# Query projection of the second attention, computed for two batches in one matmul group instead of one

## The chip, the cores and the metric

The kernel runs on one core of a Trainium2 chip, in one launch. The metric is the device time of one execution in microseconds (us), the median of several runs. The kernel before took 1522.57 us, median of 3 runs (1521.68 to 1523.81).

## What is computed

Two layers over x (4 batches, 256 rows, 512 columns), each a cross attention and a gated feed-forward layer, each added to x behind a tanh gate. All is float32; each product is made of three passes (hi times hi, hi times lo, lo times hi) of operands split into a rounded part "hi" and a rest "lo". The change concerns only the second attention:

```
q = rmsnorm((layernorm(x) @ q_proj_w.T) per head) * q_norm_w      # 32 heads of 128, 256 rows a batch
k = rmsnorm((ctx @ k_proj_w.T) per head) * k_norm_w               # 8 kv heads, 64 context rows a batch
v = ctx @ v_proj_w.T
attn = softmax(q @ k.T / sqrt(128) + mask)                        # 4 query heads share a kv head
x = x + tanh(g) * (attn @ v, heads side by side) @ o_proj_w.T
```

## The kernel before

Every engine has a program written out by hand (block.tensor, block.scalar, block.vector, block.gpsimd, block.sync), and they meet only at semaphores: `.then_inc(s, 1)` signals, `wait_ge(s, n)` waits. Within an engine everything runs in the order of the program. There is no planner.

The second attention runs over 8 groups (a kv head with its 4 query heads), each of 4 units (a batch). `jj` counts pairs of groups (0 to 3), `i` the 8 units of such a pair (`UNITS1`), `nth(jj, i)` all 32. A unit works on three units at once, in `pe_unit1`, `ac_unit1`, `ve_unit1` and `po_unit1`:

- for unit i: TensorE transposes the normalized probabilities (`pe_p1T`, L1559), ScalarE and VectorE split them (`ac_p1T`, L1734; `ve_p1T`, L1925), and TensorE multiplies them with v times Wo, 128 rows at a time (`pe_o1` with c = 0 and 1, L1586); VectorE adds each to x (`ve_add1`, L1966).
- for unit i + 1: the rest of the softmax. VectorE takes the row maximum (`ve_log_max`, L1947), GpSimd subtracts it (`po_log_sub`, L2122), ScalarE takes exp (`ac_exp1`, L1765), VectorE sums and inverts (`ve_rec1`, L1952), GpSimd multiplies (`po_norm1`, L2128).
- for unit i + 2: the scores in two halves of two heads (`pe_s1` with part 0 and 1, L1541). A matmul's columns are the keys and the unit's own queries, so that the q row's square sum comes with the scores. ScalarE copies one part (`ac_cross`, L1759), VectorE takes the square sums and adds the other part (`ve_s1`, L1936 and L1939) and after the second half gives the variance (L1942); GpSimd raises it to -1/2, multiplies, and adds the mask (`po_rms` L2104, `po_log_rms` L2112, `po_log_mask` L2118).
- for unit i + 3: q, in two parts of two heads (`pe_q1` with part 0 in bank_a and part 1 in bank_b, L517 through `project`), 24 matmuls of 256 columns each. ScalarE makes q hi and twice q hi (L1721, L1725), VectorE q lo (L1919).
- v times Wo of the group after (`pe_vw`, L1575), two quarters a unit, all in one PSUM bank: each waits until VectorE has taken the lo part of the one before (`ac_vw` L1745, `ve_vw` L1960).

The order on TensorE in a unit is `pe_p1T(i)`, `pe_s1(i+2, 0)`, `pe_vw`, `pe_q1(i+3, 0)`, `pe_o1(i, 0)`, `pe_s1(i+2, 1)`, `pe_vw`, `pe_o1(i, 1)`, `pe_q1(i+3, 1)`. VectorE begins each unit with `ve_log_max(i+1)` and then `ve_p1T(i)`. `pe_o1(i, 0)` waits for `ve_p1T(i)`, `pe_o1(i, 1)` for the add of `pe_o1(i, 0)`, `pe_s1(i+2, 1)` for `ve_s1(i+2, 0)`.

Some units have more. Weight chunks of 128x1024 are split by ScalarE (L807) and GpSimd (L1085): wk in unit 0, wq (`ac_wq1`, `po_wq1`) in units 0, 1, 4, 5, wo (`ac_wo1`) in units 1, 2, 5, 6, wv in unit 3. Ahead of the second `pe_o1`, TensorE projects v in units 1 and 5 (`pe_v1`, 12 matmuls of 256 columns) and k in unit 2 (`pe_krow`, 24 of 256 columns), and transposes k in units 4 and 6 (`pe_kT`). `po_unit1` of unit 0 runs `po_log_sub`, the wk split, `po_norm1`, the wq split, and then the chain from `po_rms` on; unit 4 does so without wk. In units 2 and 6 the wo split stands ahead of `po_norm1`.

`pe_attn1` starts the pipeline (layer norm of the last two batches among q, scores and v times Wo of the first units), `pe_tail1` and `pe_tail1_ffn` end it. SyncE loads the weights into a ring of four slots.

Of the kernel before, what the change touches and what calls it, by code (L numbers as in the profile page):

```python
# [2377 lines left out]
```

## Time and profile before

| | |
|---|---|
| median of 3 runs | 1522.57 us |
| profiled execution: time, span | 1521.96 us, 1519.9 us |
| TensorE busy (matmuls, weight loads) | 1503.8 us, 1325.0 us |
| VectorE, ScalarE, GpSimd busy | 1054.2, 801.3, 516.8 us |
| matmuls of `pe_q1` | 1536 of 256 columns |

The time of an execution is its span (first to last instruction) and 2.1 us around it. The attention of the second layer lies between about 930 and 1372 us of the span. An engine's busy time is what its instructions took; matmuls overlap, so the time from start to start of two matmuls counts, which is shorter than the duration of one.

### The profile page before, as it was taken

What the parts mean: (1) busy time and instruction counts of PE and PEld (TensorE: products, weight loads), DVE (VectorE), ACT (ScalarE), POOL (GpSimd) and SP (SyncE); (2) the same over time, 40 slices, a digit from 0 to 9 for tenths busy, and PEclk for the clock granted to TensorE, in tenths of its full rate; (3) what the DMA queues carried; (4) which work ended last, traced back from release to release, by engine and by line L of the source; (5) the groups of instructions that cost most, each with busy time, mean ns of one, the idle gap of its engine ahead of it and who ended that gap; (6) DMA issues with size and microseconds to landing.
All of it is one profiled execution on the core that took longest, in us unless ns stands there. A gap on an engine that the chain in (4) does not pass through costs nothing.

```text
span 1519.9 us, 23310 instructions
## 1 busy us (share of the span) xinstructions
PE 1503.8 (99%) x8624; PEld 1325.0 (87%) x8624; DVE 1054.2 (69%) x2268; ACT 801.3 (53%) x1622; POOL 516.8 (34%) x397
## 2 busy tenths in 40 slices
PE   9999999999999999999999999999999999999999
PEld 8888888888888888888878888899999999987887
DVE  4787778867789677887841515888888788884233
ACT  6554455544455445554533334656656666665443
POOL 4121111211112111111344445767766775640000
PEclk9999999999999999999999999999999999999999
DMA  6000100001000000000133244111111210003332
GB/s 193 25 17 26 42 29 28 15 26 31 29 29 28 15 18 26 28 22 14 30 104 104 83 118 125 43 42 56 56 43 42 70 43 22 18 16 72 73 73 90
DMA packets 102489, 74.63 MB, mean 49 GB/s; under 512 B 33904, under 2 KB 89200, under 8 KB 102384
## 3 DMA queue, kind: packets, MB, share of 16 engines
q1 hardware_dynamic: 102384, 73.23, 16.6%
q8 instruction: 65, 1.06, 0.3%
q14 instruction: 40, 0.33, 0.1%
HBM read 71.12 MB, written 2.10 MB: 48 GB/s over the span
## 4 chain that ended last, share of the span: by engine, by line
PE 93%; DVE 3%; POOL 1%; ACT 1%; issue 1%; DMA 0%; POOLq 0%; DVEq 0%; ACTq 0%
PE bank_a L517 20%; PE bank_s L517 8%; PE bank_b L517 8%; PE bank_s L562 7%; PE bank_t L1586 6%; PE bank_b L626 6%; PE bank_t L626 6%; PE bank_t L1222 5%; PE bank_t L517 4%; PE bank_s L1541 4%; PE bank_t L599 3%; PE bank_t L1575 3%; PE bank_s L613 2%; PE bank_s L611 2%; PE bank_s L610 2%; PE bank_s L599 2%
## 5 line engine op out<-in xcount | busy, mean ns | idle before, releaser
L1112 POOL TENSOR_TENSOR prob<-prob,ones 128x256 f32<-128x256 f32 x64 | 39.3, 614 | 579.8 <-ACT prob L831 579.8
L517 PE MATMUL bank_a<-xT_hi,wq_hi 128*128 128x256 f32 (+1 forms) x504 | 168.9, 335 | 0.3 <-DVE qT_lo L967 0.2
L517 PE MATMUL bank_a<-xT_hi,wq_lo 128*128 128x256 f32 (+1 forms) x504 | 168.9, 335 | 0.0
L517 PE MATMUL bank_a<-xT_lo,wq_hi 128*128 128x256 f32 (+1 forms) x504 | 168.8, 335 | 0.0
L957 DVE TENSOR_REDUCE nmax<-bank_s 128x1 f32<-128x320 f32 x256 | 115.6, 485 | 71.2 <-PE bank_s L562 71.2
L831 ACT ACTIVATE prob<-bank_s,nmax 128x320 f32<-128x320 f32 x256 | 133.9, 535 | 27.2 <-DVE nmax L957 27.2
L886 ACT ACTIVATE oT_hi<-bank_s 128x512 fp32r<-128x512 f32 x62 | 37.1, 598 | 142.9 <-PE bank_s L613 142.9
L517 PEld LDWEIGHTS bank_a<-xT_hi,wq_hi 128*128 128x128 f32 x504 | 95.4, 189 | 12.1 <-issue 0.9
L517 PEld LDWEIGHTS bank_a<-xT_lo,wq_hi 128*128 128x128 f32 x504 | 95.5, 189 | 11.0
L517 PEld LDWEIGHTS bank_a<-xT_hi,wq_lo 128*128 128x128 f32 x504 | 95.5, 189 | 9.7
L985 DVE SCALAR_TENSOR_TENSOR x_sb<-bank_b,gain,x_sb 128x512 f32<-128x512 f32 x128 | 94.9, 741 | 0.4 <-PE bank_b L626 0.3
L985 DVE SCALAR_TENSOR_TENSOR x_sb<-bank_t,gain,x_sb 128x512 f32<-128x512 f32 x128 | 94.9, 741 | 0.0
L1960 DVE TENSOR_TENSOR vw_lo<-bank_t,vw_hi 64x512 fp32r<-64x512 f32 x128 | 87.4, 683 | 2.0
L517 PE MATMUL bank_s<-xT_hi,gu_hi 128*128 128x512 f32 (+1 forms) x224 | 86.2, 386 | 1.9 <-DVE xT_lo L496 1.9
L1317 ACT ACTIVATE h_hi<-h 128x512 fp32r<-128x512 f32 x49 | 31.0, 632 | 105.5 <-DVE h L1367 54.3
L517 PE MATMUL bank_s<-xT_lo,gu_hi 128*128 128x512 f32 (+1 forms) x224 | 86.0, 385 | 0.0
L1000 DVE TENSOR_TENSOR oT_lo<-bank_s,oT_hi 128x512 fp32r<-128x512 f32 x62 | 42.9, 691 | 60.5 <-ACT oT_hi L886 60.5
L1085 POOL TENSOR_TENSOR gu_lo<-stage,gu_hi 128x1024 fp32r<-128x1024 f32 x22 | 52.8, 2398 | 90.2 <-ACT gu_hi L1294 90.2
L1745 ACT ACTIVATE vw_hi<-bank_t 64x512 fp32r<-64x512 f32 x128 | 75.7, 591 | 13.4 <-PE bank_t L1575 11.3
L992 DVE TENSOR_TENSOR pT_lo<-bank_t,pT_hi 128x512 fp32r<-128x512 f32 x124 | 80.0, 685 | 1.9
L1085 POOL TENSOR_TENSOR wq_lo<-stage,wq_hi 128x1024 fp32r<-128x1024 f32 x32 | 76.9, 2405 | 12.5 <-ACT wq_hi L807 12.3
L882 ACT ACTIVATE pT_hi<-bank_s 128x512 fp32r<-128x512 f32 x62 | 37.1, 598 | 83.1 <-PE bank_s L599 83.1
(339 smaller groups left out, 4876.8 us busy)
## 6 DMA issues: line engine op xcount, KB each, us to landing
stage<-in_wq SPq DMA_DIRECT2D x16, 512.0 KB, 3.9
stage<-in_wo SPq DMA_DIRECT2D x16, 512.0 KB, 3.4
stage<-in_wq1T SPq DMA_DIRECT2D x16, 512.0 KB, 3.6
stage<-in_wo1T SPq DMA_DIRECT2D x16, 512.0 KB, 3.6
...
```

What stands on the lines that cost most here:

```text
L517: mm = pe.matmul(out_ap, a(c), b(c), start=first and c == chunks[0] and n == 0, stop=last and c == chunks[-1] and n == len(passes) - 1)
L562: mm = pe.matmul(bank_s[j % 2][:, 0:KVL0], q[:, s, q0:q0 + P], kk[:, b, :], start=n == 0, stop=n == 2)
L599: mm = pe.transpose(pT_bank_of(i, step, last)[:, j * P:(j + 1) * P], pT_chunk(i, j, c), ident[:, :])
L626: mm = pe.matmul(wo_bank[c][:, :], o[:, q0:q0 + P], w[:, par, hh, :], start=n == 0, stop=n == 2)
L831: ac.activation(prob[:, i % 2, j, 0:KVL0], bank_s[j % 2][:, 0:KVL0], ACT.Exp, bias=nmax[:, j:j + 1], accum_out=rsum[:, i % 2, j:j + 1]).th ...
L957: ve.tensor_reduce(nmax[:, j:j + 1], bank_s[j % 2][:, 0:KVL0], AX_X, ALU.max, negate=True).then_inc(a_max, 1)
L985: ve.scalar_tensor_tensor(out=x_sb[:, t, :], in0=wo_bank[c][:, :], scalar=gain[:, i % 2, j:j + 1], in1=x_sb[:, t, :], op0=ALU.mult, op1=AL ...
L992: ve.tensor_tensor(pT_lo[:, c, :], bank[:, :], f32(pT_hi[:, c, :]), ALU.subtract).then_inc(a_tlo, 1)
L1085: po.tensor_tensor(dst, src, f32(hi), ALU.subtract).then_inc(done, 1)
L1222: mm = pe.matmul(ffn_acc[n][q][:, :], t[h][:, par, q * P:(q + 1) * P], t[w][:, par, :], start=f == 0 and k == 0, stop=f == nf - 1 and k == ...
L1586: mm = pe.matmul(o1_bank[:, :], p[:, hp, c * P:(c + 1) * P], w[:, i // 2 % 2, i % 2, hp, :], start=hp == 0 and k == 0, stop=hp == 1 and k ...
L1960: ve.tensor_tensor(vw_lo[rows, a, b, c, :], w1_bank[rows, :], f32(vw_hi[rows, a, b, c, :]), ALU.subtract).then_inc(b_wlo, 1)
```

## The change

`pe_q1` no longer takes one unit and two heads, but a pair of units p (two neighbouring batches of one group) and one head h: a job of 12 matmuls of 512 columns, both batches at once. There are 64 jobs (16 pairs, 4 heads); even heads go to bank_a, odd ones to bank_b, and a job waits until VectorE has read the job two before it. q1T_hi, q1T_2hi and q1T_lo are twice as long, and `pe_s1` takes its batch's half. The jobs for heads 0 to 2 of the next pair stand at the end of odd units; that for head 3 stands in even units, behind `pe_s1(i+2, 0)` and ahead of `pe_vw`. On ScalarE and VectorE the evacuations stand in the same places; in even units `ac_exp1` and `ve_rec1` of unit i + 1 are moved ahead of that of head 3, and this ahead of the evacuations of `pe_vw`. GpSimd's and SyncE's programs are as before. The start and the tail are reordered to match. The transposed odd probabilities of the tail go to the buffer of wv instead of that of wk, and ln_out, ad_row and tgad share memory with buffers of the attention.

```
-        def pe_q1(pe, jj, i, part):
-
-            b = i % BATCH
-            if b == 0:
-                pe.wait_ge(b_wq_lo, group(jj, i) * 2 + part + 1)
-            for hh in range(2):
-                mm = project(pe, (bank_a, bank_b)[part][:, hh * SEQ:(hh + 1) * SEQ],
-                             (lambda k: wq1_hi[:, part, k, hh * HD:(hh + 1) * HD],
-                              lambda k: wq1_lo[:, part, k, hh * HD:(hh + 1) * HD]),
-                             (lambda k: xT_hi[:, k, b * SEQ:(b + 1) * SEQ], lambda k: xT_lo[:, k, b * SEQ:(b + 1) * SEQ]))
-            mm.then_inc(b_q, 1)
+        def job(p, h):
+            return GH1 * p + h + 1
+
+        def pe_q1(pe, p, h):
+
+            g, part, hh, n = p // 2, h // 2, h % 2, job(p, h)
+            pe.wait_ge(b_wq_lo, g * 2 + part + 1)
+            if n > 2:
+                pe.wait_ge(b_qlo, n - 2)
+            cols = slice(p % 2 * 2 * SEQ, (p % 2 + 1) * 2 * SEQ)
+            project(pe, (bank_a, bank_b)[hh][:, :],
+                    (lambda k: wq1_hi[:, part, k, hh * HD:(hh + 1) * HD],
+                     lambda k: wq1_lo[:, part, k, hh * HD:(hh + 1) * HD]),
+                    (lambda k: xT_hi[:, k, cols], lambda k: xT_lo[:, k, cols])).then_inc(b_q, 1)
 
...
-            pe.wait_ge(b_qlo, n + 1)
-            pe.wait_ge(b_q2, n + 1)
+            done = job(nth(jj, i) // 2, 2 * part + 1)
+            pe.wait_ge(b_qlo, done)
+            pe.wait_ge(b_q2, done)
             for h in (2 * part, 2 * part + 1):
                 for c in range(TB):
-                    for lo, q in enumerate((q1T_hi, q1T_lo)):
-                        mm = pe.matmul(s1_block(i, h, c), q[:, h, c * P:(c + 1) * P], kq_moving(i, h, c, lo),
+                    rows = slice(i % 2 * SEQ + c * P, i % 2 * SEQ + (c + 1) * P)
+                    for lo, q in enumerate((q1T_hi[:, h, :], q1T_lo[:, h, :])):
+                        mm = pe.matmul(s1_block(i, h, c), q[:, rows], kq_moving(i, h, c, lo),
                                        start=lo == 0, stop=lo == 1)
...
-        p1T_odd = tuple(t[:, :, :, :].rearrange("p w c n -> p w (c n)")[:, :, 0:SEQ] for t in (wk1_hi, wk1_lo))
+        p1T_odd = tuple(t[:, :, :, :].rearrange("p w c n -> p w (c n)")[:, :, 0:SEQ] for t in (wv1_hi, wv1_lo))
...
         def pe_unit1(pe, jj, i, last):
-            ahead2, ahead3 = not (last and i + 2 >= UNITS1), not (last and i + 3 >= UNITS1)
+            ahead2, odd, p = not (last and i + 2 >= UNITS1), i % 2, (nth(jj, i) + 3) // 2
             pe_p1T(pe, jj, i, last)
             if ahead2:
                 pe_s1(pe, jj, i + 2, 0)
+            if not odd:
+                pe_q1(pe, p, 3)
+            if ahead2:
                 pe_vw(pe, jj, i // 2 + 1, i % 2 * 2)
-            if ahead3:
-                pe_q1(pe, jj, i + 3, 0)
             pe_o1(pe, jj, i, 0)
             if ahead2:
                 pe_s1(pe, jj, i + 2, 1)
...
                 if i in KT_UNITS:
                     pe_kT(pe, jj + 1, KT_UNITS.index(i), t1_bank)
             pe_o1(pe, jj, i, 1)
-            if ahead3:
-                pe_q1(pe, jj, i + 3, 1)
+            if odd:
+                for h in range(3):
+                    pe_q1(pe, p, h)
 
         def pe_tail1(pe, jj):
 
             pe_p1T(pe, jj, 4, True)
             pe_s1(pe, jj, 6, 0)
+            pe_q1(pe, 4 * jj + 3, 3)
             pe_vw(pe, jj, 3, 0)
-            pe_q1(pe, jj, 7, 0)
             pe_s1(pe, jj, 6, 1)
             pe_p1T(pe, jj, 5, True)
             pe_o1(pe, jj, 4, 0)
             pe_vw(pe, jj, 3, 1)
             pe_s1(pe, jj, 7, 0)
             pe_o1(pe, jj, 4, 1)
-            pe_q1(pe, jj, 7, 1)
             pe_o1(pe, jj, 5, 0, p1T_odd)
             pe_vw(pe, jj, 3, 2)
             pe_s1(pe, jj, 7, 1)
...
-            pe_q1(pe, 0, 0, 0)
+            pe_q1(pe, 0, 0)
             pe.wait_ge(F[0]["x"], NT)
-            pe_q1(pe, 0, 0, 1)
+            pe_q1(pe, 0, 1)
             pe.wait_ge(b_krs, 1)
             pe_kT(pe, 0, 0, kv1_bank)
             pe_kT(pe, 0, 1, bank_s[1])
             pe_vw(pe, 0, 0, 0, first=True)
-            pe_ln(pe, 2, 2, ln2_banks)
+            pe_q1(pe, 0, 2)
             pe.wait_ge(b_klo, 2)
             pe_s1(pe, 0, 0, 0, first=True)
-            pe_q1(pe, 0, 1, 0)
+            pe_q1(pe, 0, 3)
             pe_vw(pe, 0, 0, 1)
+            pe_ln(pe, 2, 2, ln2_banks)
             pe_s1(pe, 0, 0, 1)
-            pe_q1(pe, 0, 1, 1)
+            pe_vw(pe, 0, 0, 2)
             pe.wait_ge(l_lo, 2 * NT + 6)
             pe_ln(pe, 2, 3, ln2_banks)
-            pe_vw(pe, 0, 0, 2)
             pe_s1(pe, 0, 1, 0)
-            pe_q1(pe, 0, 2, 0)
+            pe_vw(pe, 0, 0, 3)
+            pe.wait_ge(l_lo, 3 * NT)
+            pe_q1(pe, 1, 0)
             pe_s1(pe, 0, 1, 1)
-            pe_vw(pe, 0, 0, 3)
-            pe_q1(pe, 0, 2, 1)
-            pe.wait_ge(l_lo, 3 * NT)
+            pe_q1(pe, 1, 1)
+            pe_q1(pe, 1, 2)
...
-        def ac_q1_hi(ac, jj, i, part):
-            src = (bank_a, bank_b)[part][:, :].rearrange("p (h n) -> p h n", h=2)
-            ac.wait_ge(b_q, 2 * nth(jj, i) + part + 1)
-            ac.activation(q1T_hi[:, 2 * part:2 * part + 2, :], src, ACT.Copy).then_inc(b_qhi, 1)
-
-        def ac_q1_twice(ac, jj, i, part):
-            ac.wait_ge(b_qhi, 2 * nth(jj, i) + part + 1)
-            ac.activation(q1T_2hi[:, 2 * part:2 * part + 2, :], f32(q1T_hi[:, 2 * part:2 * part + 2, :]), ACT.Copy,
-                          scale=2.0).then_inc(b_q2, 1)
-
-        def ac_q1(ac, jj, i, part):
-            ac_q1_hi(ac, jj, i, part)
-            ac_q1_twice(ac, jj, i, part)
+        def ac_q1(ac, p, h):
+            n = job(p, h)
+            ac.wait_ge(b_q, n)
+            ac.activation(q1T_hi[:, h, :], (bank_a, bank_b)[h % 2][:, :], ACT.Copy).then_inc(b_qhi, 1)
+            ac.wait_ge(b_qhi, n)
+            ac.activation(q1T_2hi[:, h, :], f32(q1T_hi[:, h, :]), ACT.Copy, scale=2.0).then_inc(b_q2, 1)
...
-                ac.wait_ge(b_q, 16 * jj + 8 * (n - 1) + 6 + part + 1)
+                ac.wait_ge(b_q, job(2 * (2 * jj + n) - 1, 2 * part + 1))
...
             ac_p1T(ac, jj, i)
             if ahead2:
                 ac_cross(ac, jj, i + 2, 0)
+            if not odd:
+                ac_exp1(ac, jj, i + 1)
+                ac_q1(ac, p, 3)
...
                 ac_vw(ac, jj, i // 2 + 1, i % 2 * 2)
-            if not (last and i + 1 >= UNITS1):
-                ac_exp1(ac, jj, i + 1)
-            if ahead3:
-                ac_q1(ac, jj, i + 3, 0)
+            if odd:
+                if not (last and i + 1 >= UNITS1):
+                    ac_exp1(ac, jj, i + 1)
             if i % BATCH == 0 and more:
...
-            if ahead3:
-                ac_q1(ac, jj, i + 3, 1)
+            if odd:
+                for h in range(3):
+                    ac_q1(ac, p, h)
...
-        def ve_q1(ve, jj, i, part):
-            ve.wait_ge(b_qhi, 2 * nth(jj, i) + part + 1)
-            ve.tensor_tensor(q1T_lo[:, 2 * part:2 * part + 2, :],
-                             (bank_a, bank_b)[part][:, :].rearrange("p (h n) -> p h n", h=2),
-                             f32(q1T_hi[:, 2 * part:2 * part + 2, :]), ALU.subtract).then_inc(b_qlo, 1)
+        def ve_q1(ve, p, h):
+            ve.wait_ge(b_qhi, job(p, h))
+            ve.tensor_tensor(q1T_lo[:, h, :], (bank_a, bank_b)[h % 2][:, :], f32(q1T_hi[:, h, :]), ALU.subtract).then_inc(b_qlo, 1)
...
         def ve_unit1(ve, jj, i, last):
-            ahead2, ahead3 = not (last and i + 2 >= UNITS1), not (last and i + 3 >= UNITS1)
+            ahead2, odd, p = not (last and i + 2 >= UNITS1), i % 2, (nth(jj, i) + 3) // 2
             if not (last and i + 1 >= UNITS1):
                 ve_log_max(ve, jj, i + 1)
             ve_p1T(ve, jj, i)
             if ahead2:
                 ve_s1(ve, jj, i + 2, 0)
+            if not odd:
+                ve_rec1(ve, jj, i + 1)
+                ve_q1(ve, p, 3)
+            if ahead2:
                 ve_vw(ve, jj, i // 2 + 1, i % 2 * 2)
-            if not (last and i + 1 >= UNITS1):
-                ve_rec1(ve, jj, i + 1)
-            if ahead3:
-                ve_q1(ve, jj, i + 3, 0)
+            if odd:
+                if not (last and i + 1 >= UNITS1):
+                    ve_rec1(ve, jj, i + 1)
             ve_add1(ve, jj, i, 0)
             if ahead2:
                 ve_s1(ve, jj, i + 2, 1)
...
             ve_add1(ve, jj, i, 1)
-            if ahead3:
-                ve_q1(ve, jj, i + 3, 1)
+            if odd:
+                for h in range(3):
+                    ve_q1(ve, p, h)
```

## Rows read from the trace of the kernel before

**Rows 1.** The page: busy time by engine, and the granted clock in 40 slices.
```profile
PE 1503.8 (99%) x8624; PEld 1325.0 (87%) x8624; DVE 1054.2 (69%) x2268; ACT 801.3 (53%) x1622; POOL 516.8 (34%) x397
...
PEclk9999999999999999999999999999999999999999
```

**Rows 2.** Busy time in windows: eight units, from a pe_p1T to that eight units on.
```profile
1123.42:1227.56 104.14, 104.14 (x742) 97.89 (x741) 87.41 (x257) 64.80 (x114) 73.60 (x52) 1.00 0.16 47
```

**Rows 3.** Groups by line and form, whole span: pe_q1's matmuls, and the first layer's.
```profile
L517 PE MATMUL bank_a<-xT_hi,wq_hi 128*128 128x512 f32 x248 | 96.7, 390 | 0.3 <-DVE qT_lo L967 0.2
...
L517 PE MATMUL bank_a<-xT_hi,wq_hi 128*128 128x256 f32 x256 | 72.3, 282 | 0.0
```

**Rows 4.** Timeline of PE, feed-forward layer: first and last of 20 successive 512-column matmuls.
```profile
759.81 0.39 PE L517 MATMUL bank_s<-xT_lo,gu_hi 128*128 128x512 f32 x1
...
764.11 0.39 PE L517 MATMUL bank_s<-xT_hi,gu_lo 128*128 128x512 f32 x1
```

**Rows 5.** Chain of waits: start, us, what; from the end of a second scores half.
```profile
1118.65 0.69 PE bank_t L1575 x3
1119.34 1.37 PE bank_t L1586 x6
1120.71 2.87 PE bank_b L517 x24
1123.59 0.44 PE bank_t L1559 x4
1124.02 0.96 PE bank_s L1541 x8
1124.98 0.69 PE bank_t L1575 x3
1125.68 2.87 PE bank_a L517 x24
```

**Rows 6.** Timelines of ACT, DVE and POOL in the same stretch.
```profile
1118.68 0.38 ACT L1759 ACTIVATE logit<-bank_s 128x256 f32<-128x256 f32 x1 [1.08 <-PE bank_s L1541]
...
1120.40 0.16 DVE L1942 TENSOR_SCALAR q_var<-q_ss 128x8 f32<-128x8 f32 x1
...
1120.64 1.65 POOL L2104 TENSOR_TENSOR q_rms<-q_var,neg_half 128x8 f32<-128x8 f32 x1 [2.05 <-DVE q_var L1942]
...
1123.57 1.29 POOL L2118 TENSOR_TENSOR logit<-logit,mask_sb 128x512 f32<-128x512 f32 x1
...
1124.90 0.69 DVE L1947 TENSOR_REDUCE mx<-logit 128x8 f32<-128x512 f32 x1
1125.50 0.68 DVE L1925 TENSOR_TENSOR p1T_lo<-bank_t,p1T_hi 128x512 fp32r<-128x512 f32 x1
```

**Rows 7.** Groups by line, 1071 to 1174 us: busy us, mean ns, idle before.
```profile
L1960 DVE TENSOR_TENSOR vw_lo<-bank_t,vw_hi 64x512 fp32r<-64x512 f32 x32 | 21.9, 683 | 0.5
L1745 ACT ACTIVATE vw_hi<-bank_t 64x512 fp32r<-64x512 f32 x32 | 18.9, 592 | 3.0 <-PE bank_t L1575 2.5
...
L1966 DVE SCALAR_TENSOR_TENSOR x_sb<-bank_t,tg,x_sb 128x512 f32<-128x512 f32 x16 | 11.9, 744 | 0.1
...
L1725 ACT ACTIVATE kq<-kq 128x512 fp32r<-128x512 f32 x16 | 10.1, 634 | 0.5
L1085 POOL TENSOR_TENSOR wq_lo<-stage,wq_hi 128x1024 fp32r<-128x1024 f32 x4 | 9.6, 2410 | 0.1
...
L2128 POOL TENSOR_TENSOR prob1n<-prob,rinv 128x512 f32<-128x512 f32 x8 | 8.4, 1046 | 10.5 <-DVE rinv L1954 10.5
...
L1952 DVE TENSOR_REDUCE sum<-prob 128x8 f32<-128x512 f32 x8 | 5.5, 687 | 0.2
...
L1765 ACT ACTIVATE prob<-logit 128x512 f32<-128x512 f32 x8 | 5.1, 632 | 0.2
L1721 ACT ACTIVATE kq<-bank_a 128x512 fp32r<-128x512 f32 x8 | 4.8, 598 | 3.5 <-PE bank_a L517 3.5
...
L807 ACT ACTIVATE wq_hi<-stage 128x1024 fp32r<-128x1024 f32 x4 | 4.2, 1050 | 0.0
```

More of the change, by code:

```diff
@@ L182, in flamingo_two_layers @@
         p1T_lo = sb(r1, "p1T_lo", [P, 2, SEQ], F32R)
+        wk1_hi = sb(r1, "wk1_hi", [P, 2, KC, HD], F32R)
+        wk1_lo = sb(r1, "wk1_lo", [P, 2, KC, HD], F32R)
         q_ss = sb(r1, "q_ss", [P, TB, GH1])
@@ L192, in flamingo_two_layers @@
         r1.close()
+        WQ1, WO1, WKV1, V1, KR = 4 * KC * HD * 2, 2 * GH1 * DM, 4 * KC * HD, 4 * 3 * CTX, 8 * HD
+        r2 = ExitStack()
+        sb(r2, "behind_rows", [P, 2 * VW + K1 + 3 * Q1 + 4 * L1 + WQ1 + WO1 + WKV1 + V1 + KR])
+        ad_row = sb(r2, "ad_row", [P, DM])
+        tgad = sb(r2, "tgad", [P, DM])
+        ln_out = sb(r2, "ln_out", [P, 4, DM])
+        r2.close()
         def bank(name):
@@ L1884, in ac_attn1 @@
             ac.wait_ge(F[0]["x"], NT)
-            ac_q1(ac, 0, 0, 0)
-            ac_q1(ac, 0, 0, 1)
+            ac_q1(ac, 0, 0)
+            ac_q1(ac, 0, 1)
             ac_kT(ac, 0, 0, kv1_bank)
@@ L1889, in ac_attn1 @@
             ac_vw(ac, 0, 0, 0)
+            ac_q1(ac, 0, 2)
+            ac_cross(ac, 0, 0, 0, first=True)
+            ac_q1(ac, 0, 3)
+            ac_vw(ac, 0, 0, 1)
             ac_ln(ac, 2, 2, ln2_banks)
-            ac_cross(ac, 0, 0, 0, first=True)
-            ac_q1(ac, 0, 1, 0)
-            ac_vw(ac, 0, 0, 1)
             ac_cross(ac, 0, 0, 1)
-            ac_q1(ac, 0, 1, 1)
+            ac_vw(ac, 0, 0, 2)
             ac_ln(ac, 2, 3, ln2_banks)
-            ac_vw(ac, 0, 0, 2)
             ac_cross(ac, 0, 1, 0, first=True)
+            ac_vw(ac, 0, 0, 3)
             ac_exp1(ac, 0, 0, first=True)
-            ac_q1(ac, 0, 2, 0)
+            ac_q1(ac, 1, 0)
             ac_cross(ac, 0, 1, 1)
-            ac_vw(ac, 0, 0, 3)
-            ac_q1(ac, 0, 2, 1)
+            ac_q1(ac, 1, 1)
+            ac_q1(ac, 1, 2)
             for jj in range(KV1 // 2 - 1):
@@ L1993, in ve_unit1 @@
         def ve_unit1(ve, jj, i, last):
-            ahead2, ahead3 = not (last and i + 2 >= UNITS1), not (last and i + 3 >= UNITS1)
+            ahead2, odd, p = not (last and i + 2 >= UNITS1), i % 2, (nth(jj, i) + 3) // 2
             if not (last and i + 1 >= UNITS1):
@@ L2030, in ve_tail1 @@
             ve_rec1(ve, jj, 5)
+            ve_q1(ve, 4 * jj + 3, 3)
             ve_vw(ve, jj, 3, 0)
-            ve_q1(ve, jj, 7, 0)
             ve_s1(ve, jj, 6, 1)
@@ L2069, in ve_attn1 @@
             ve_knorm(ve, 0)
-            ve_q1(ve, 0, 0, 0)
+            ve_q1(ve, 0, 0)
             ve_ln_norm(ve, 2, 2)
-            ve_q1(ve, 0, 0, 1)
+            ve_q1(ve, 0, 1)
             ve_kT(ve, 0, 0, kv1_bank)
@@ L2075, in ve_attn1 @@
             ve_vw(ve, 0, 0, 0)
-            ve_ln_lo(ve, 2, 2, ln2_banks)
+            ve_q1(ve, 0, 2)
             ve_s1(ve, 0, 0, 0)
             ve_ln_stats(ve, 2, 3, lambda t: x_after[2](ve, t))
-            ve_q1(ve, 0, 1, 0)
+            ve_q1(ve, 0, 3)
             ve_vw(ve, 0, 0, 1)
+            ve_ln_lo(ve, 2, 2, ln2_banks)
             ve_s1(ve, 0, 0, 1)
             ve_ln_norm(ve, 2, 3)
-            ve_q1(ve, 0, 1, 1)
+            ve_vw(ve, 0, 0, 2)
             ve_ln_lo(ve, 2, 3, ln2_banks)
-            ve_vw(ve, 0, 0, 2)
             ve_log_max(ve, 0, 0)
             ve_s1(ve, 0, 1, 0)
+            ve_vw(ve, 0, 0, 3)
             ve_rec1(ve, 0, 0)
-            ve_q1(ve, 0, 2, 0)
+            ve_q1(ve, 1, 0)
             ve_s1(ve, 0, 1, 1)
-            ve_vw(ve, 0, 0, 3)
-            ve_q1(ve, 0, 2, 1)
+            ve_q1(ve, 1, 1)
+            ve_q1(ve, 1, 2)
             for jj in range(KV1 // 2 - 1):
```

17 lines of the change are left out of this document (4 added, 13 removed).

## The prediction, made before the changed kernel was run

> **What bounds the kernel now.** I read the page first. TensorE is busy for 1503.8 of 1519.9 us at full granted clock in every slice; VectorE, at 69%, is next [rows 1]. Eight units of the second attention take 104.14 us, and TensorE is busy for all of it, VectorE for 87.4, GpSimd for 73.6, ScalarE for 64.8 [rows 2]. So matmuls saved there count in full, and any wait of TensorE counts in full. The groups by form show what the change works on: q's 1536 matmuls of 256 columns, and the first layer's of 512 [rows 3]. Their durations overlap, so I take starts. Then I follow one unit in the chain of waits and in the timelines of the other engines, because TensorE never waits in it only as long as each hand-over is covered by other matmuls. The reader is to look at how much cover each has.
>
> **The matmuls.** A part of two heads, 24 matmuls of 256 columns, takes 2.87 us [rows 5], 0.1196 each. Twenty successive matmuls of 512 columns start within 4.30 us, so 19 steps of 0.2263 [rows 4]; a job of 12 takes 2.72. The other end: six of pe_o1 take 1.37 to 1.39 [rows 5], 0.23 each, or 2.78 a job. 64 parts of 2.87 become 64 jobs, so the gain is 64 x 0.15 = 9.6 us, or 64 x 0.09 = 5.8. I take 9.6, as rows 4 are of the same helper and moving operand. The Trainium skill ("TensorE: Matmul & The Clock Gate", "Wait — 56ns, not 53.3ns?") has matmuls start N / 2.4 GHz plus 2.5 ns apart. By that, a part would take 2.62 us, a job 2.59, and the gain would be 2 us. Here the rows disagree: a halved count saves 2 x 0.1196 - 0.2263 = 0.013 us for each matmul gone, five times that.
>
> **The cover that goes.** The second half of the scores of unit i + 2 ends at 1118.65 [rows 5]. ScalarE's copy starts at 1118.68, VectorE reaches the variance at 1120.40, GpSimd works from 1120.64 to 1124.86, VectorE takes the maximum at 1124.90 and p1T_lo, which stands behind it, from 1125.50 to 1126.18 [rows 6]. pe_o1(i+1, 0) waits for the last. The chain takes 7.53 us. TensorE covers it with pe_vw, pe_o1, q, pe_p1T, scores, pe_vw, q: 0.69 + 1.37 + 2.87 + 0.44 + 0.96 + 0.69 + 2.87 = 9.89 [rows 5], 2.4 to spare. From an odd unit to an even one the three new jobs cover it amply. But from an even unit i to the odd one neither q part is left: head 3 runs ahead of the second scores half. The cover is 0.69 + 1.37 + 0.44 + 0.96 + 0.69 = 4.15. TensorE must stand still for 7.53 - 4.15 = 3.4 us in each pair.
>
> **One pair, step by step.** Let t = 0 at the start of head 0's job, with durations from [rows 5 to 7]: exp 0.63, the subtraction and the normalizing product 1.05, a split 1.05 on ScalarE and 2.41 on GpSimd [rows 7]. The three jobs end at 8.16; the wait of head 2's for head 0's lo part costs nothing, as this is out at 0.17 + 2.72 + 0.60 + 0.69 = 4.2, ahead of 5.44. Even unit: pe_p1T and scores to 9.56, head 3 to 12.28, pe_vw 12.97, pe_o1 14.36, scores 15.31. VectorE: head 2's lo at 9.6, maximum 10.2, p1T_lo 10.8, square sums and add (some 1.3) 12.1; GpSimd's subtraction and exp end at 12.0, sum and reciprocal at 13.0. Head 3 is out at 13.7 (0.17 + 0.60 + 0.69, or ScalarE's second copy 0.63), in time for the scores at 14.36. Then ScalarE's vw_hi (2 x 0.6) from 13.7, VectorE's vw_lo (2 x 0.7) to 15.75: the second pe_vw waits 0.45 us for the bank. The add (0.74) ends at 16.5, pe_o1(i, 1) runs to 17.9, the variance is out at 17.9. In a unit where ScalarE has a wk or wo split (1.05) ahead of vw_hi, all this is 1.05 later: TensorE has waited 1.5, its unit ends at 19.0, the variance is out at 18.9. GpSimd's 4.2, the maximum and p1T_lo (1.35) bring pe_o1(i+1, 0) to 23.4 or 24.5; TensorE is there at 20.0 or 21.1: 3.4 again. Behind it VectorE has square sums, vw_lo, sum and reciprocal (0.96), add: the second pe_vw waits 0.3, pe_o1(i+1, 1) is allowed 4.35 us after the first starts and TensorE is there after 3.4: 1.0 more, unless pe_v1 (1.43) lies between.
>
> **The four kinds of pair.** Units 6 and 7 (wo split): 1.5 + 3.4 + 0.3 + 1.0 = 6.2. Units 0 and 1: GpSimd has wk (2.41), the normalizing product (1.05) and wq (2.41) in a row from 14.8, and reaches the power only at 20.7, not 18.9; pe_o1 starts at 26.2, waits 5.1; with pe_v1: 1.5 + 5.1 + 0.3 = 6.9. Units 4 and 5: wq ends at 18.4, pe_o1 starts at 23.8; on the way pe_p1T(5) waits for the k transpose's lo part behind vw_lo on VectorE, 2.4, then 1.2: 0.45 + 2.4 + 1.2 + 0.3 = 4.4. Units 2 and 3: pe_krow gives 2.87 us of cover, but the k power stands in front of the mask on GpSimd; pe_o1 starts at 26.1 against 23.5: 1.4 + 2.6 + 0.3 + 1.0 = 5.3. Together 22.8 for eight units, three times 68.4. The last four full units have neither wk nor krow: 4.6 + 6.2 = 10.8.
>
> **Start, tail, the rest.** In the start, pe_ln of batch 3 now has only a pe_vw between it and the scores on which VectorE's norm waits; I estimate 1.4 us from the same durations, in the tail 1.3 (the sixth unit's probabilities lose one part of cover). The ends are 0 and 6 for both together. The tail's other buffer and the shared memory add no instruction and cost 0; that goes as long as wk is read before the layer norm writes there, which the order of the programs has. DMAs are the same in number and queue and more spread, 47 GB/s before [rows 2]. Evacuations keep their size and count (64 x 512 columns either way), 0.
>
> **Sum.** 68.4 + 10.8 + 2.7 - 9.6 = +72.3 us on the profiled execution's 1521.96 (0.6 under the median): 1594.
>
> **Rivals.**
> (a) Only the chain's stalls appear, because the vw bank and the add are handed over faster than my queueing has them: 3 x (5.1 + 2.6 + 3.6 + 3.4) + 2 x 3.4 - 9.6 = +41, 1564. For it: VectorE overlaps starts, 0.60 apart for instructions of 0.68 [rows 6]. Against: I have used these starts. 8%.
> (b) On the other side: TensorE stays covered and only the matmuls' gain is left, 1522 - 9.6 = 1512. Its place is pe_o1 of odd units. It decides where the chain from scores to p1T_lo is below 4.15 us. For it: VectorE has 17 us free in eight units [rows 2]. Against: GpSimd's three passes alone are 4.2, and nothing in their program changes. 4%, with 1% at the middle (no change, where the stalls just eat 9.6).
> (c) The clock. All slices show full clock [rows 1], and no row shows a wait as long as those here. If the granted clock fell to half in each stall and stayed so to the odd unit's end, its 4.4 us of matmuls would double: 15 x 4.4 = 66 us at most; half that, 1627. The Trainium skill (same page, "HAM oscillation — how this bites in real kernels") says that long enough gaps put TensorE back to the lower level. 7%, as most stalls here are short beside the work around them.
> (d) That the change doesn't do what it says: the jobs run as 256 columns. The diff rules it out but for 1%; it would be 1604.
>
> **Chances and range.** The forecast has 79%; its own range is 1572 to 1616 (each of fifteen pairs 1.4 us off, matmul gain 5.8 to 9.6, start and tail 0 to 6). With the nearer parts of (a) and (c) I give 1567 to 1618. A measurement of this kernel tells 0.2% (3 us) from no change. Slower by more 0.95, within 0.01, faster 0.04.
>
> **What would show it.** q's groups at L517 with 768 matmuls of 512 columns and none of 256, 0.226 us apart. In PE's waits, pe_o1's group (L1586) on VectorE's p1T_lo, near 3.4 us and once per pair, 5 in unit 1; smaller waits of pe_vw (L1575) on vw_lo and of pe_o1 on x. On VectorE the maximum waits for GpSimd's mask in odd units only. Eight units take 104.1 + 22.8 - 2.4 = 124.5 us. It would be wrong if pe_o1 of odd units starts without waiting, if the maximum waits elsewhere, or if the clock row falls under 1.

## The result, and the profile of the changed kernel

The changed kernel takes 1604.92 us (median of 4 runs, 1603.84 to 1608.14) beside 1522.28 us for the kernel before in the same session: a ratio of 1.0543, 95% interval 1.0531 to 1.0556, or 82.6 us more. The profiled execution took 1604.17 us, its span 1602.3 us. The forecast was 1594.0 with a range of 1567 to 1618.

The page of the changed kernel, the rows that answer to [rows 1]:
```profile
PE 1524.2 (95%) x7856; PEld 1296.4 (81%) x7856; DVE 1064.0 (66%) x2268; ACT 805.1 (50%) x1622; POOL 515.1 (32%) x397
...
PEclk9999999999999999999999999999999999899999
```
768 matmuls have gone, yet TensorE is busy 20.4 us longer and stands still for 78 us (1602.3 - 1524.2) where it was 16. The matmuls that are left would need 1503.8 - 9.6 = 1494.2 us at the pace of the kernel before, so 30 us are matmuls that ran slower than there, and 62 us are new waits: 62 + 30 - 9.6 = 82. The other engines execute as many instructions as before. Nearly all of it is in the second attention; busy time by unit shows it, for eight units from a pe_p1T on, the ones that answer to [rows 2]. Columns: window, length, PE, PEld, DVE, ACT and POOL busy (instructions), granted clock, DMA share, GB/s.
```profile
1095.64:1106.43 10.79, 9.56 (x52) 7.91 (x50) 8.37 (x28) 8.50 (x14) 5.22 (x4) 1.00 0.04 13
1106.43:1129.08 22.65, 18.00 (x88) 14.90 (x86) 15.67 (x37) 9.27 (x16) 16.30 (x11) 0.92 0.29 88
1129.08:1142.69 13.61, 12.38 (x75) 10.75 (x74) 9.58 (x31) 8.52 (x15) 7.12 (x5) 1.00 0.12 39
1142.69:1161.37 18.68, 16.49 (x75) 13.62 (x75) 12.56 (x35) 7.65 (x13) 10.74 (x8) 0.91 0.10 29
1161.37:1173.63 12.26, 9.86 (x53) 8.05 (x52) 10.71 (x32) 8.03 (x14) 6.31 (x5) 1.00 0.06 14
1173.63:1191.72 18.09, 17.72 (x87) 14.75 (x87) 12.68 (x34) 9.17 (x16) 12.94 (x9) 0.91 0.23 80
1191.72:1204.30 12.58, 9.83 (x54) 8.06 (x52) 10.10 (x32) 8.00 (x14) 6.25 (x5) 1.00 0.13 42
1204.30:1221.93 17.63, 15.53 (x75) 12.37 (x76) 10.79 (x32) 6.83 (x12) 8.22 (x7) 1.00 0.00 1
...
sum 126.29, PE 109.36 PEld 90.40 DVE 90.44 ACT 65.97 POOL 73.10; mean PE 13.67 PEld 11.30 DVE 11.31 ACT 8.25 POOL 9.14
```
Eight units take 126.29 us where they took 104.14. TensorE idles 16.9 of them, and is busy for 109.36 where 104.14 less the gain of sixteen jobs, 16 x 0.15, or 101.7, would do. The odd units hold the three jobs and most of the loss; in three of four the granted clock is below 1.

TensorE's waits in the changed kernel. Columns: what waited, who released it, us in total, times, longest.
```profile
PE bank_t L1596 <- DVE p1T_lo L1929: 27.7, 14, 3.2
PE bank_t L1585 <- DVE vw_lo L1964: 18.5, 19, 1.4
PE bank_t L1569 <- DVE kq L1992: 10.8, 6, 2.1
PE bank_t L1596 <- DVE x_sb L1970: 3.8, 4, 1.5
```
The first is pe_o1 of odd units waiting for p1T_lo, 14 times: once in each pair. The second is pe_vw on its bank, the third pe_p1T on k's transposes, which share its bank, the fourth pe_o1's second half on the add.

On VectorE the maximum waits for GpSimd's mask in the four odd units of these eight, 1.6 to 2.1 us each, and in no even one.

The chain of waits through the worst of them, in unit 1 (start, us, what), to hold against [rows 5] and [rows 6]:
```profile
1102.26 2.38 POOL wk_lo L1090
1104.63 1.00 POOL prob1n L2136
1105.63 2.36 POOL wq_lo L1090
...
1108.11 1.66 POOL q_rms L2112
...
1109.83 1.05 POOL logit L2120
...
1110.95 1.27 POOL logit L2126
...
1112.25 0.69 DVE mx L1951
1112.93 0.61 DVE p1T_lo L1929
...
1113.59 2.93 PE bank_t L1596 x6
```
GpSimd does a split of wk, the product for prob1n and a split of wq in a row, reaches the power only at 1108.11, and everything behind it is serial up to TensorE. Six matmuls of pe_o1 then take 2.93 us, where [rows 5] has 1.37. The timeline shows why:
```profile
1113.59 0.80 PE L1596 MATMUL bank_t<-vw_hi,p1T_hi 128*128 128x512 f32 x1 [3.23 <-DVE p1T_lo L1929]
1114.18 0.63 PE L1596 MATMUL bank_t<-vw_lo,p1T_hi 128*128 128x512 f32 x1
...
1115.88 0.63 PE L1596 MATMUL bank_t<-vw_hi,p1T_lo 128*128 128x512 f32 x1
```
They start 0.43 us apart instead of 0.23. The granted clock of this stretch (1113.59 to 1116.20) is 0.50, the lower of its two levels, 1.2 GHz, after a wait of 3.23 us and one of 1.42 shortly before.

### The profile page after: what moved, and what is told of

Same layout as the page of the kernel before. It is cut to its first block, busy times and chain, and to the rows that moved or that the text cites. A ratio compares the mean times of both kernels' runs of the same rounds, so it can differ in the third digit from the quotient of the medians.

```text
span 1602.3 us, 21835 instructions
## 1 busy us (share of the span) xinstructions
PE 1524.2 (95%) x7856; PEld 1296.4 (81%) x7856; DVE 1064.0 (66%) x2268; ACT 805.1 (50%) x1622; POOL 515.1 (32%) x397
## 3 DMA queue, kind: packets, MB, share of 16 engines
q1 hardware_dynamic: 102384, 73.23, 15.5%
## 4 chain that ended last, share of the span: by engine, by line
PE 81%; POOL 7%; DVE 5%; issue 3%; ACT 3%; DMA 0%; POOLq 0%; DVEq 0%; ACTq 0%
PE bank_a L522 19%; PE bank_s L522 8%; PE bank_s L567 7%; PE bank_b L522 6%; PE bank_b L631 5%; PE bank_t L631 5%; PE bank_t L1227 4%; PE bank_t L522 4%; PE bank_t L1596 4%; PE bank_t L604 3%; PE bank_s L616 2%; PE bank_s L618 2%; PE bank_s L615 2%; PE bank_s L604 2%; PE bank_s L1551 2%
## 5 line engine op out<-in xcount | busy, mean ns | idle before, releaser
L522 PE MATMUL bank_a<-xT_hi,wq_hi 128*128 128x512 f32 x376 | 146.5, 390 | 0.3 <-DVE qT_lo L972 0.2
L522 PE MATMUL bank_a<-xT_hi,wq_lo 128*128 128x512 f32 x376 | 146.4, 389 | 0.0
L522 PE MATMUL bank_a<-xT_lo,wq_hi 128*128 128x512 f32 x376 | 146.3, 389 | 0.0
L1090 POOL TENSOR_TENSOR wo_lo<-stage,wo_hi 128x1024 fp32r<-128x1024 f32 x32 | 76.7, 2399 | 25.8 <-ACT wo_hi L812 25.8
L1596 PE MATMUL bank_t<-vw_hi,p1T_hi 128*128 128x512 f32 x120 | 54.9, 458 | 30.1 <-DVE p1T_lo L1929 27.7
L522 PEld LDWEIGHTS bank_a<-xT_hi,wq_hi 128*128 128x128 f32 x376 | 70.6, 188 | 15.8 <-issue 0.9
L522 PEld LDWEIGHTS bank_a<-xT_lo,wq_hi 128*128 128x128 f32 x376 | 70.6, 188 | 14.8
L522 PEld LDWEIGHTS bank_a<-xT_hi,wq_lo 128*128 128x128 f32 x376 | 70.6, 188 | 14.8
```

Source lines behind the costliest of these rows:

```text
L522: mm = pe.matmul(out_ap, a(c), b(c), start=first and c == chunks[0] and n == 0, stop=last and c == chunks[-1] and n == len(passes) - 1)
L1090: po.tensor_tensor(dst, src, f32(hi), ALU.subtract).then_inc(done, 1)
L1596: mm = pe.matmul(o1_bank[:, :], p[:, hp, c * P:(c + 1) * P], w[:, i // 2 % 2, i % 2, hp, :], start=hp == 0 and k == 0, stop=hp == 1 and k ...
```

## The experiments

Two theories stood at the outset. Cover: q's jobs were what TensorE did while the scores' chain ran through ScalarE, VectorE and GpSimd, and with three jobs at the end of odd units that cover is at the wrong place. Rival: the loss is mostly the clock, or the load of GpSimd or VectorE as such, whatever the order. The expectations also name a queueing rival: head 3's eviction, which stands ahead of that of v times Wo, makes VectorE and ScalarE late. The kernel before was timed again beside each batch and had medians of 1521.99 to 1523.68 us; Four kernels ran once (one job in the middle, the two without the mask, v and wo first in the changed kernel); the other times are medians of four or five.

**One and two jobs back in the middle of odd units.** In TensorE's program (ScalarE's and VectorE's evictions move alike, behind exp and reciprocal), with K = 1 and K = 2:
```
             if odd:
+                for h in range(K):
+                    pe_q1(pe, p, h)
             pe_o1(pe, jj, i, 0)
...
-                for h in range(3):
+                for h in range(K, 3):
                     pe_q1(pe, p, h)
```


> Head 0's job is moved from the end of odd units into them, ahead of pe_o1(i, 0); the other jobs stay. Cover theory (TensorE stands still because the chain from the scores of an even unit to p1T_lo of the odd one, 7.5 us, is covered by 4.15 us only): the cover grows to 6.9 us, the 27.7 us of waits of pe_o1 for p1T_lo fall to 3 or less, the granted clock is back at 1.00 in most odd units, and the time is 1548 to 1560 us. Queueing rival (VectorE and ScalarE are late because head 3's evacuation stands ahead of that of pe_vw in even units): this is untouched, so p1T_lo comes as late as before against the scores and the time stays above 1590 us.

Measured, in a single run: 1571.68 us, 33 less than the changed kernel. The waits on p1T_lo fell from 27.7 to 2.5 us (5 of them), those on x_sb rose to 8.6. It missed its range, 1548 to 1560, on the high side.

> Heads 0 and 1 both stand in the middle of odd units, head 2 at their end, head 3 in even units. Cover theory: both directions have some 9.6 us of cover against a chain of 7.5 to 8.5, no pe_o1 waits for p1T_lo, the clock is 1.00 throughout; what is left is the wait of pe_vw for vw_lo in even units (0.5 to 1.5 us each, some 15 in all) and some 5 us in start and tail, against 9.6 us gained by the 512 columns: 1522 to 1538 us, near 1530. Queueing rival: above 1590 us.

Measured: 1553.51 us, ratio 1.0195 (1.0178 to 1.0212), 15.5 above the upper end of its range and far below the 1590 of the queueing rival. TensorE's busy time and waits of this kernel:
```profile
PE 1504.3 (97%) x7856; PEld 1286.8 (83%) x7856; DVE 1057.8 (68%) x2268; ACT 805.3 (52%) x1622; POOL 515.6 (33%) x397
...
PE bank_t L1585 <- DVE vw_lo L1969: 18.6, 19, 1.4
PE bank_t L1569 <- DVE kq L1997: 10.9, 6, 2.1
```
No wait on p1T_lo is left, and those on x_sb are back at 1.7 us. The place of two of the three jobs is therefore worth 51 of the 82.6 us. The profiled executions are 49 us apart: 29 are idle time of TensorE (78.1 and 48.9 us), the other 20 are matmuls that ran slower (busy 1524.2 and 1504.3 us), so less than two thirds of what the order costs is waiting itself. What is left was under-estimated in both expectations: the waits on kq, which neither had in its sum, stay though jobs stand ahead of them, and TensorE's busy time is still 10 us above the 1494.2.

**The clock by itself.** Twelve matmuls of 512 columns, whose result nobody reads, ahead of pe_o1 in odd units of the changed kernel:
```
+            if odd:
+                for _ in range(12):
+                    pe.matmul(bank_a[:, :], xT_hi[:, 0, 0:P], xT_hi[:, 0, 0:512], start=True, stop=True)
             pe_o1(pe, jj, i, 0)
```


> The changed kernel with 12 matmuls of 512 columns (2.7 us) on a free bank ahead of pe_o1(i, 0) in each odd unit, where TensorE stood still; nothing reads them. If the fallen clock costs time of its own, the mean granted clock goes from 0.986 to 0.998 or more and the time falls by 5 to 20 us, to 1584 to 1599. If the clock's price is hidden behind the other waits, the clock rises and the time stays within 3 us of 1604. If the place was not idle for want of work (the chain did not bind), the time rises by up to 14 x 2.7 = 38 us.

Measured: 1601.24 us, ratio 1.051 (1.0492 to 1.0527), mean clock 0.998 after 0.986 in the changed kernel.
```profile
PE bank_t L1596 <- DVE x_sb L1973: 4.6, 5, 1.5
PE bank_t L1596 <- DVE p1T_lo L1932: 2.5, 5, 0.5
```
The time lies 2.2 us above the range for a clock that costs time of its own, and within the 3 us of 1604 that were to mean a hidden price. That reading does not hold, as the expectation had left out that the filling is longer than the waits which it replaces: 38 us of useless work (14 x 2.72) went in, waits of 25.2 us on p1T_lo went out, 0.8 came in on x_sb, and the time fell by 3.7, so some 17 us of slowed matmuls went too. TensorE's busy time says nearly the same: 1524.2 + 38.1 would be due, and it is 1546.6, 15.7 less. This holds the clock's price and the slow restarts behind the waits that went, and this run doesn't part them; it is not all of the clock's price either, as the granted clock of unit 5 is still 0.92 here. Filling is no way to have it back, as the filling costs about what it saves.

**One pass of GpSimd's less in the chain**, in the changed kernel and in the one before. The add of the mask on the scores is left out:
```
-            po.tensor_tensor(l4, l4, m, ALU.add).then_inc(b_mask, 1)
...
-            po.tensor_tensor(logit[:, i % 2], logit[:, i % 2], wide(q_rms[:, :], CTX), ALU.mult).then_inc(b_log, 1)
+            po.tensor_tensor(logit[:, i % 2], logit[:, i % 2], wide(q_rms[:, :], CTX), ALU.mult).then_inc(b_mask, 1)
```


> The changed kernel without GpSimd's pass that adds the mask (a part of the computation left out; one pass of 1.29 us in each unit). Cover theory: this pass lies in the chain of each odd unit's wait, 14 waits fall by 1.35 us each, 19 us, and the clock falls less often, another 0 to 15: 1570 to 1585 us. Queueing rival: GpSimd has slack, the time stays above 1598 us.

Measured, in a single run: 1587.65 us, 17 less, 2.7 above its range and well below the 1598 of the queueing rival. The waits on p1T_lo fell from 27.7 us to 10.9, those on x_sb rose from 3.8 to 6.9:
```profile
PE bank_t L1596 <- DVE p1T_lo L1929: 10.9, 8, 1.9
PE bank_t L1596 <- DVE x_sb L1970: 6.9, 8, 1.5
```

> The kernel before without GpSimd's add of the mask on the scores (left out: that add). In it TensorE did not wait for this chain, so nothing is to come of it: 1520 to 1524 us. With the changed kernel the same edit gave 17 us. If GpSimd's load were part of the bound already in the kernel before, it would be 1510 or less.

Measured, in a single run: 1522.27 us beside 1522.95, no change, as expected, with GpSimd busy for 475.7 us instead of 516.8 [rows 1]. The same 1.3 us pass is free where the chain has cover and costs 17 us where it has none. GpSimd's load as such is not the bound of the kernel before.

**The order of v's and wo's matmuls.** In even units pe_vw stood ahead of head 3's job before the change; put back there (on ScalarE and VectorE too, where exp, sum and reciprocal also go back behind the eviction of v and wo), in the kernel with two jobs in the middle and in the changed kernel:
```
-            if not odd:
-                pe_q1(pe, p, 3)
             if ahead2:
                 pe_vw(pe, jj, i // 2 + 1, i % 2 * 2)
+            if not odd:
+                pe_q1(pe, p, 3)
```


> Head 0 and head 1 stand in the middle of odd units, head 2 at their end, head 3 in even units, and in even units the matmuls of v and wo stand ahead of head 3's job again, as they did before the change. Cover theory: in the run without this last edit TensorE waited 18.6 us in 19 waits for vw_lo. With pe_vw earlier its eviction chain on ScalarE and VectorE is also ahead of q's square and q_var, so pe_vw of the following odd unit finds its bank free: 18.6 us fall to under 4 us, about 1535 to 1541 us. The 10.9 us of waits on kq (the transposes of k) stay. Rival, that TensorE's time is set by VectorE's and GpSimd's total load rather than by the order: the waits move to x_sb and p1T_lo in even units, time stays 1548 to 1555 us.

Measured: 1544.08 us, ratio 1.014 (1.0123 to 1.0157), 9.4 less than with head 3 ahead: between the range of the expectation and that of its rival.
```profile
PE bank_s L1551 <- DVE q1T_lo L1930: 12.5, 15, 1.0
PE bank_t L1569 <- DVE kq L1997: 9.5, 6, 1.6
...
PE bank_t L1585 <- DVE vw_lo L1969: 0.6, 1, 0.6
```
The waits on vw_lo went as expected, but head 3's q1T_lo now comes too late for the second scores of the same unit, a wait that no expectation had.

> The changed kernel, three jobs at the end of odd units kept, with only this: in even units the matmuls of v and wo, and their work on ScalarE and VectorE, stand ahead of head 3's job. Cover theory: vw_lo's waits (18.5 us) nearly go, but p1T_lo's waits (27.7 us in 14), which come from the chain of three heads that have one cover less, stay or grow as the time saved on TensorE is waited out there: 1590 to 1603 us. Rival, that the order of v and wo caused both: p1T_lo's waits fall too, by half or more, and the time is under 1575 us.

Measured, in a single run: 1593.9 us, inside its range. The waits on p1T_lo are 30.9 us in 14 waits, those on q1T_lo 11.6 in 15, those on vw_lo 0.6 in one. So this order removes vw_lo's waits and not p1T_lo's: the queueing rival is right about the former and wrong about the latter.

**The wide matmuls by themselves.** The kernel with two jobs in the middle, each job as two halves of 256 columns into one bank:
```
+            for half in range(2):
+                at = (p % 2 * 2 + half) * SEQ
+                mm = project(pe, (bank_a, bank_b)[hh][:, half * SEQ:(half + 1) * SEQ],
...
+                             (lambda k: xT_hi[:, k, at:at + SEQ], lambda k: xT_lo[:, k, at:at + SEQ]))
+            mm.then_inc(b_q, 1)
```


> Same order as the run with two heads in the middle (1553.5 us), but each job is 24 matmuls of 256 columns into the two halves of its bank instead of 12 of 512. Tells the term of the wide matmuls by itself: 64 jobs by 2.87 - 2.72 = 0.15 us is 9.6 us if the weight loads and the pitch are as in the kernel before, so 1561 to 1565 us. If the wide matmuls bring only what lies beside no other wait, half of it: 1557 to 1560 us. If the wider matmuls lose through the clock what they gain in pitch, no difference: 1551 to 1555 us.

Measured: 1565.87 us, ratio 1.0277 (1.026 to 1.0295), 12.4 more than with 512 columns: 0.9 above the highest of the three expectations. By unit, the third even unit and the odd one behind it, in this kernel:
```profile
1146.18:1158.58 12.40, 10.02 (x66) 8.69 (x65) 10.75 (x32) 8.03 (x14) 7.67 (x7) 1.00 0.07 15
1158.58:1176.69 18.11, 18.11 (x122) 17.18 (x123) 11.91 (x34) 9.17 (x16) 12.57 (x9) 0.91 0.26 79
```
and in the one with 512 columns:
```profile
1139.78:1152.03 12.25, 9.83 (x54) 8.05 (x52) 10.80 (x33) 8.03 (x14) 7.81 (x7) 1.00 0.06 16
1152.03:1168.14 16.11, 16.11 (x87) 13.89 (x88) 11.95 (x34) 9.17 (x16) 12.42 (x9) 1.00 0.26 87
```
A unit with one job is 0.15 longer, as forecast, and a unit with three would be 0.45; this one is 2.0 longer, because its clock fell (0.91) and the other's did not, after nearly the same idle time in the unit ahead (2.38 and 2.42 us). So 9.6 us of the 12.4 fit the matmuls, and the rest fits the clock, which the same idle time takes down in one kernel and not in the other. Its four runs point the same way: at mean granted clocks of 0.994 and 0.998 this kernel took 1567.83 and 1563.67 us. No run holds the clock fixed.

**Looking for a better order.** Two more placements, and the transposes of k in units 3 and 7 instead of 4 and 6, so that jobs lie between them and the pe_p1T that needs their bank. First, with heads 0 and 1 still in the middle of odd units, no job in even units and heads 2 and 3 at the end of odd ones; v and wo, exp, sum and reciprocal stand as in the kernel before:
```
-            if not odd:
-                pe_q1(pe, p, 3)
...
-                for h in range(2, 3):
+                for h in range(2, 4):
                     pe_q1(pe, p, h)
```


> Even units have no job: heads 0 and 1 stand in the middle of odd units, heads 2 and 3 at their end (the start gives head 3 of the second pair too). Cover theory: no scores wait for a head 3 that was just projected (12.5 us in the run with v and wo ahead, 1544.1 us), and the second scores of an odd unit have the jobs of heads 2 and 3, 5.4 us, as their cover, while the 7.5 us chain for the even unit's p1T_lo has that and the scores and v's matmuls ahead, so p1T_lo's waits stay under 5 us. The transposes of k stay where they are, at the end of even units, and pe_p1T waits for them 9 to 18 us. Together 1529 to 1538 us. Rival: an even unit without a job is only 7 us of TensorE's work, less than GpSimd's 4.6 us of softmax plus 7 us of splits need there, so the waits on p1T_lo or prob1n come back with 15 us or more, and the time is over 1542 us.

Measured: 1570.15 us, ratio 1.0315 (1.0299 to 1.033), as the rival had it, though it named the wrong waits: 13.8 us are on kq, 8.4 on x_sb, 7.4 on p1T_lo and 0.8 on prob1n. Then the same with the transposes moved, and with them, on VectorE, the normalization of k to a place ahead of the first add of unit 3:
```
-        KROW_UNIT, KT_UNITS, V1_UNITS = 2, (4, 6), (1, 5)
+        KROW_UNIT, KT_UNITS, V1_UNITS = 2, (3, 7), (1, 5)
```


> The order of the run before in this batch, and the two transposes of k of each eight units stand in units 3 and 7 instead of 4 and 6, so the two jobs at the end of odd units, 5.4 us, lie between them and the matmul that needs their bank again (what they waited for took 2.4 us). Cover theory: the kq waits, 9 to 11 us, go. What is left is the kernel before with jobs of 512 columns: 1522.3 less 9.6 to 12.4 us, plus restart costs and the waits that any order leaves, 1511 to 1520 us, faster than both kernels. Rival: an engine other than TensorE now bounds even units (VectorE or GpSimd), and the time stays at 1524 us or more.

Measured: 1556.42 us, ratio 1.0225 (1.0211 to 1.0239). TensorE's waits here:
```profile
PE bank_t L1598 <- DVE x_sb L1974: 10.1, 13, 1.3
PE bank_t L1587 <- DVE vw_lo L1968: 7.5, 8, 1.0
PE bank_t L1598 <- DVE p1T_lo L1933: 7.4, 14, 0.5
```
The waits on kq are gone, 13.8 us in the run before and none here. That the time is 13.7 us less is no proof that they were worth just that: those on vw_lo and x_sb rose by 4.6 us together, and TensorE's busy time fell by 4.4 (1515.7 and 1511.3). The time is 36 us above the upper end of the expectation, and on the rival's side: in an even unit without a job TensorE is busy for 7.3 us of 8.6, and VectorE for 7.7.

Next, with k's transposes left there, heads 0 and 1 in the middle of odd units and head 2 at their end, head 3 goes directly behind pe_p1T in even units, on all three engines:
```
             pe_p1T(pe, jj, i, last)
+            if not odd:
+                pe_q1(pe, p, 3)
             if ahead2:
                 pe_s1(pe, jj, i + 2, 0)
-            if not odd:
-                pe_q1(pe, p, 3)
```


> Heads 0 and 1 in the middle of odd units, head 2 at their end, and head 3 in even units right behind the transposes of the probabilities, ahead of the first scores; its eviction on ScalarE and VectorE likewise. The transposes of k stand in units 3 and 7. Cover theory: head 3's q1T_lo has the first scores, v's matmuls and the output's, 3 us, before the second scores need it (12.5 us of waits go), the matmuls of v and wo have their own chain in the order before (the 18.6 us of vw_lo go), p1T_lo has head 3's job as its cover in even units, and k's waits go as in the last run. Against the 1544.1 us of the run with v and wo ahead that is 22 us of waits and up to 3 us for their restarts: 1517 to 1524 us; at or below 1519 it beats both kernels. Rival: VectorE's queue as a whole sets the pace, and taking waits away at one place makes them at the next (x_sb, vw_lo, logit), as in the last run: 1535 to 1550 us.

Measured: 1545.22 us, ratio 1.0145 (1.0127 to 1.0164), in the rival's range and 21 above the expectation's. The waits on kq and those of the fifteen even units on q1T_lo are gone; their place is taken by others, and the first row of TensorE's waits is now:
```profile
PE bank_t L1587 <- DVE vw_lo L1971: 17.0, 18, 1.3
```
So the sum and reciprocal were taken from in front of vw_lo, with exp on ScalarE:
```
-            if not odd:
-                ve_rec1(ve, jj, i + 1)
             if ahead2:
                 ve_vw(ve, jj, i // 2 + 1, i % 2 * 2)
+            if not odd:
+                ve_rec1(ve, jj, i + 1)
```


> The kernel of the last run (1545.2 us) with only this: in even units ScalarE's exp and VectorE's sum and reciprocal stand behind the eviction of v and wo instead of ahead of it. There TensorE waited 17.0 us in 18 waits for vw_lo, and VectorE's sum and reciprocal (0.9 us) stood right ahead of vw_lo. Cover theory: nearly all of the 13 to 14 waits in even units go, 13 to 17 us, as the exp chain still has 4.4 us of TensorE's work for its cover; the one of 1.4 us in unit 1 of each four, where GpSimd splits wq, stays: 1527 to 1533 us, above the kernel before by about 3 x 1.4 x 2 us, restarts and the jobs moved into the start. Rival, that the waits only move on to prob1n or p1T_lo of the next unit: 1540 to 1548 us. At or below 1519 it would beat the kernel before, which I give one chance in ten.

Measured: 1550.77 us, ratio 1.0183 (1.0169 to 1.0197): 5.6 us slower. TensorE's waits:
```profile
PE bank_t L1598 <- DVE x_sb L1977: 10.2, 13, 1.5
PE bank_t L1587 <- DVE vw_lo L1971: 9.9, 18, 1.0
```
VectorE in one even unit of this kernel, from its timeline; lines left out run back to back:
```profile
1114.57 0.30 DVE L1947 SCALAR_TENSOR_TENSOR bank_s<-bank_s,ident 128x128 f32<-128x128 f32 x1 [0.24 <-ACT logit L1768]
...
1116.00 1.41 DVE L1971 TENSOR_TENSOR vw_lo<-bank_t,vw_hi 64x512 fp32r<-64x512 f32 x2
1117.44 0.69 DVE L1963 TENSOR_REDUCE sum<-prob 128x8 f32<-128x512 f32 x1
1118.16 0.20 DVE L1965 RECIPROCAL rinv<-sum 128x8 f32<-128x8 f32 x1
1118.39 0.75 DVE L1977 SCALAR_TENSOR_TENSOR x_sb<-bank_t,tg,x_sb 128x512 f32<-128x512 f32 x1
...
1120.42 1.40 DVE L1971 TENSOR_TENSOR vw_lo<-bank_t,vw_hi 64x512 fp32r<-64x512 f32 x2
```
From 1114.57 to 1121.82 VectorE works for 7.04 of 7.25 us. The 0.9 us taken from in front of the first vw_lo now stand in front of the add and of all behind it: the waits on vw_lo fell by 7.1 us and those on x_sb rose from 1.7 to 10.2. So the waits only moved on, which is what the rival had, but to the add, not to prob1n or p1T_lo as it said, and the time is above its range too (1540 to 1548). No order tried here beats the kernel before; the best, 1544.1 us, is 1.4% behind it.

## Why the forecast held, and which of its steps did not

**The forecast of slower, and its main mechanism, held.** Moving one or two jobs back took p1T_lo's waits away, taking 1.3 us out of the chain took 16.8 us of them away, and putting v and wo first did not. The maximum waited where I had said, in odd units alone.

**The moment at which p1T_lo comes** was right where I can compare it. Behind the start of head 0's job, pe_o1 of the odd unit starts at 26.1 us in units 0 and 1 (forecast 26.2), 26.2 in units 2 and 3 (26.1), 24.0 in units 4 and 5 (23.8) and 24.4 in units 6 and 7 (24.5).

**The waits by term, for eight units.** Forecast 22.8 us, measured 16.9. p1T_lo: 12.3 forecast, 3.2 + 2.2 + 0.4 + 1.3 = 7.1 measured. This term was over-sized by 5, as TensorE came later than I had it to the same moment: it had met other waits and slow matmuls. Of the sign that I had named, near 3.4 us once in each pair and 5 in unit 1, the places are right and the sizes are not. pe_vw: 4.9 in even units, 4.0 measured, and 1.2 in odd ones, 1.4 measured, all of it in unit 1. k's transposes: 2.4 forecast, 2.1 + 1.5 measured; that pe_p1T(7) waits too was missed, where I had only pe_p1T(5). The add: 2.0 forecast, 0.8 measured.

**The clock is the step that failed.** The likeliest case gave it nothing, and the test that I named for being wrong, the clock row under 1, came true: one slice of the page and three of four odd units. The matmuls of eight units take 7.6 us more than the 101.7 that they need. In the kernel with two jobs in the middle, at full clock and with seven waits where the changed kernel has twelve, that excess is 1.8 (103.49 busy in eight units), or 0.25 a wait. Twelve waits make 3.0, the rest, 4.6 us, is the clock's, 16 for the stage of 28 units. The price of a wait is uncertain, though: two waits of unit 7, at full clock, cost some 0.4 us each beyond themselves (last section). At that price the five waits that only the changed kernel has make 2.2, and the clock is left with 7.6 - 1.8 - 2.2 = 3.6, or 13 for the stage. By this estimate it is 13 to 16 us; the filled kernel gives 16 to 17 with some restarts in it. My rival (c) had the mechanism, put 33 us on it and gave it 7%. In the trace the clock fell behind a wait of 3.23 us in unit 1 and behind waits of 2.19 and 2.12 us in units 3 and 5. The Trainium skill says that long enough gaps between matmuls put TensorE back to its lower level ("TensorE: Matmul & The Clock Gate", "HAM oscillation — how this bites in real kernels"), and in this the trace agrees.

**The total came close because two misses have opposite signs.** For eight units: waits 22.8 forecast and 16.9 measured, slowed matmuls 0 and 7.6, together 22.8 and 24.5. By pair the additions are 8.1, 5.5, 4.8 and 6.1 us (33.44, 32.29, 30.35, 30.21 less 25.3, 26.8, 25.6, 24.1, which are the same pairs before, 25.93, 27.35, 26.16 and 24.70, each less four times 0.15) beside 6.9, 5.3, 4.4 and 6.2 forecast, in the order of the units.

**By stage**, the profiled execution is 10 us above the forecast: 1.5 ahead of the first pe_p1T (969.41; the kernel before 964.73), 3.9 in the 24 units, 2.6 in the last four, 2.1 behind them, where I had expected a gain.

**The matmul term** was right in pitch: jobs of 12 start 2.72 us apart. The kernel of narrow halves shows 12.4 us, of which 9.6 fit the term, and its even units, with one job each at full clock, are 0.15 us longer than those with 512 columns. The estimate from the rule of the Trainium skill (same page, "Wait — 56ns, not 53.3ns?") was 2 us in all, 0.03 a job; here the measurement decides, and it is five times that.

**Rivals.** (a), only the chain's stalls, falls: 33 of the 61 us that TensorE waits in units are on vw_lo, kq and x_sb, and its 1564 had nothing for the clock. (b), covered and faster, falls with the 14 waits on p1T_lo. (d) falls: no q matmul of 256 columns is left, 768 of 512 are there.
